# First block of a gated-recurrence and LoRA-expert kernel: another order on ScalarE and VectorE, statistics in pieces, Wo by feature group, the second block's projections by halves of K

**Profiler page.** The page is one execution under the profiler, slowest core; times in us unless marked ns, Lnnn a source line. Parts: engine busy times, 40 slices in busy tenths (PEclk is TensorE's granted clock), DMA queues, the critical chain, the costliest instruction groups (busy, mean ns, idle before and its releaser), DMA issues.

```text
span 524.6 us, 7248 instructions
## 1 busy us (share of the span) xinstructions
PE 515.6 (98%) x2598; PEld 440.6 (84%) x2598; DVE 416.8 (79%) x795; ACT 281.9 (54%) x620; POOL 56.0 (11%) x71
## 2 busy tenths in 40 slices
PE   7999899999999999999999999999999999999997
PEld 7878688898898888988889988889888888898887
DVE  7779997699668987789758997689966898678573
ACT  5686235521996149941699207973199623973020
POOL 3030210012000120002100020000300012000110
PEclk9999899999999999999999999999999999999999
DMA  7821040011301231012400114002140110000202
GB/s 260 324 99 43 0 161 0 33 69 46 135 2 41 81 121 40 1 42 81 161 0 1 61 62 160 1 1 102 26 156 1 41 73 8 1 1 2 80 1 80
DMA packets 15796, 34.07 MB, mean 65 GB/s; under 512 B 1680, under 2 KB 1680, under 8 KB 15632
## 3 DMA queue, kind: packets, MB, share of 16 engines
q1 hardware_dynamic: 15760, 33.61, 17.6%
HBM read 25.18 MB, written 8.42 MB: 64 GB/s over the span
## 4 chain that ended last, share of the span: by engine, by line
PE 88%; DVE 6%; DMA 3%; ACT 1%; issue 1%; SPq 0%; DVEq 0%; ACTq 0%
PE psum_m L899 10%; PE psum_m L900 10%; PE psum_m L901 10%; PE psum_f L899 5%; PE psum_f L901 5%; PE psum_f L900 5%; PE psum_i L900 5%; PE psum_i L901 5%; PE psum_i L899 5%; PE psum_g L900 5%; PE psum_g L899 5%; PE psum_g L901 5%; PE psum_t L899 3%; PE psum_t L901 3%; PE psum_t L900 3%; DMA x_seq<-in_x 2%
## 5 line engine op out<-in xcount | busy, mean ns | idle before, releaser
L899 PE MATMUL psum_m<-wffn_h,x2T_h 128*128 128x324 f32 x188 | 59.2, 315 | 0.0
L438 ACT ACTIVATE decay<-psum_f 128x512 f32<-128x512 f32 x32 | 18.6, 583 | 74.4 <-PE psum_f L901 73.9
L900 PE MATMUL psum_m<-wffn_l,x2T_h 128*128 128x324 f32 x188 | 58.3, 310 | 0.0
L901 PE MATMUL psum_m<-wffn_h,x2T_l 128*128 128x324 f32 x188 | 58.2, 310 | 0.0
L899 PE MATMUL psum_f<-xnT_h,wproj_h 128*128 128x512 f32 (+1 forms) x132 | 52.4, 397 | 2.3 <-DVE xnT_l L634 2.2
L901 PE MATMUL psum_f<-xnT_h,wproj_l 128*128 128x512 f32 (+1 forms) x132 | 51.7, 392 | 0.0
L900 PE MATMUL psum_f<-xnT_l,wproj_h 128*128 128x512 f32 (+1 forms) x132 | 51.7, 391 | 0.0
L899 PE MATMUL psum_g<-xnT_h,wproj_h 128*128 128x512 f32 x128 | 50.7, 396 | 0.3 <-DVE gate L667 0.3
L899 PE MATMUL psum_i<-xnT_h,wproj_h 128*128 128x512 f32 x128 | 50.6, 396 | 0.0
L900 PE MATMUL psum_i<-xnT_l,wproj_h 128*128 128x512 f32 x128 | 50.6, 395 | 0.0
L900 PE MATMUL psum_g<-xnT_l,wproj_h 128*128 128x512 f32 x128 | 50.6, 395 | 0.0
(11 more groups left out here) (182 smaller groups left out, 1246.4 us busy)
## 6 DMA issues: line engine op xcount, KB each, us to landing
x_seq<-in_x SPq DMA_DIRECT2D x7, 1024.0 KB, 5.4
xT<-in_xT SPq DMA_DIRECT2D x7, 1024.0 KB, 7.6
out<-outb SPq DMA_DIRECT2D x28, 256.0 KB, 2.0
stats_bc<-stats_row SPq DMA_DIRECT2D x7, 512.0 KB, 3.5
x_seq<-in_x SPq DMA_DIRECT2D x4, 256.0 KB, 3.3
x<-in_wo SPq DMA_DIRECT2D x1, 1024.0 KB, 6.2
out<-x SPq DMA_DIRECT2D x4, 256.0 KB, 2.0
x<-in_wproj SPq DMA_DIRECT2D x3, 256.0 KB, 4.0
```

The lines of the kernel that those rows point to most:

```text
L438: nc.scalar.activation(decay[:, :], bank[QF][:, :], ACT.Sigmoid).then_inc(s_decay, 1)
L899: nc.tensor.matmul(dst, lh, rh, start=start and t == 0, stop=False)
L900: nc.tensor.matmul(dst, lh, rl, start=False, stop=False)
L901: last = nc.tensor.matmul(dst, ll, rh, start=False, stop=stop and t == len(terms) - 1)
```

**Old kernel.**

- time, median of 3 runs: 526.24 us (525.94 to 526.51)
- the profiled execution's own time: 526.38 us
- its span in the profile: 524.6 us
- TensorE busy: 515.6 us (98%)
- VectorE busy: 416.8 us (79%)
- ScalarE busy: 281.9 us (54%)
- chain that ended last, share of TensorE: 88%
- TensorE's longest waits: for `xnT_l`; for `expert_no` (start); for `xn` at the norm before the experts: 2.2; 1.5; 1.1 in two
- TensorE's waits for `gate`; for `osq_part`: 0.3; 0.2

**Reference program.**

```python
xn = layernorm(x)
i_raw, f_raw, g = xn @ Wi, xn @ Wf, xn @ Wg
i = silu(i_raw) * sigmoid(-f_raw)
o = scan(a=sigmoid(f_raw), b=i)              # h[t] = a[t] * h[t-1] + b[t]
rms = o * rsqrt(mean(o * o) + 1e-5)
x = x + (rms * g_norm_weight * silu(g)) @ Wo
xn = layernorm(x)
w = top2(softmax(xn @ gate_w.T)), renormalised, times 16
x = x + xn @ W.T + sum_e w[e] * (xn @ A[e].T) @ B[e].T
```

**Patch.** The weights of feature chunk 3 of the expert layer are loaded into the tile `xn` and no longer into `stats_bc`, and their load is issued ahead of Wo's. The first block gets an own order of operations on ScalarE and on VectorE. The sums and squares for the next block's norm are spread in pieces over groups 1 and 2. The statistics are sent after group 2's `og_lo`, ahead of a part of the Wo split. At the end of the first block, VectorE makes the low part of the first half of `xT` before `mean_square` and before it applies the scale to the second half, and it makes that of the second half after the first residual. TensorE multiplies Wo by feature group, with a wait for each group, and takes f, i, g of the second block's group 0 by halves of K.

```diff
-        for area, ks in ((3, slice(0, 2)), (6, slice(3, 4)), (4, slice(2, 3))):
+        for area, ks, at in ((3, slice(0, 2), 0), (3, slice(3, 4), 2 * FW), (4, slice(2, 3), 0)):
...
-            load_group(G_WO)
-            for g in (G_FFN3, G_FFN2, G_B):
+            for g in (G_FFN3, G_WO, G_FFN2, G_B):
                 load_group(g)
...
+            def first_block(now, nxt):          # ScalarE
+
+                split_weights(G1)
+                split_weights(G2)
+                forget(now, 0)
+                put(now, 0)
+                split_weights(G3)
+                output_gate(now, 0)
+                square(now, 0)
+                split_weights(G_FFN01)
+                og_hi(now, 0)
+                forget(now, 1)
+                norm1_sums(None, nxt, (0, 1))
+                put(now, 1)
+                norm1_sums(None, nxt, (2, 3))
+                split_weights(G_FFN3)
+                output_gate(now, 1)
+                norm1_squares(nxt, (0,))
+                square(now, 1)
+                og_hi(now, 1)
+                forget(now, 2)
+                scale_wo((0, 1))
+                put(now, 2)
+                norm1_squares(nxt, (1, 2))
+                output_gate(now, 2)
+                square(now, 2)
+                norm1_squares(nxt, (3,))
+                og_hi(now, 2)
+                forget(now, 3)
+                scale_wo((2, 3))
+                put(now, 3)
+                split_weights(G_FFN2)
+                output_gate(now, 3)
+                square(now, 3)
+                og_hi(now, 3)
+                split_weights(G_B)
+                for k in range(2):
+                    t1_hi(now, nxt, k)
...
+            def first_block(now, nxt):          # VectorE
+
+                split_weights(G1)
+                split_weights(G2)
+                silu_i(now, 0)
+                scan(now, 0)
+                gated(now, 0)
+                split_weights(G3)
+                og_lo(now, 0)
+                silu_i(now, 1)
+                scan(now, 1)
+                gated(now, 1)
+                og_lo(now, 1)
+                split_weights(G_FFN3)
+                split_wo((0, 1))
+                silu_i(now, 2)
+                scan(now, 2)
+                gated(now, 2)
+                og_lo(now, 2)
+                norm1_send(nxt)
+                split_wo((2, 3))
+                silu_i(now, 3)
+                scan(now, 3)
+                gated(now, 3)
+                og_lo(now, 3)
+                squares_transposed(now)
+                norm1_centre(nxt, 0)
+                partial_sums(now)
+                norm1_apply(nxt, 0)
+                norm1_centre(nxt, 1)
+                t1_lo(nxt, 0)
+                mean_square(now)
+                norm1_apply(nxt, 1)
+                residual(now, 0)
+                t1_lo(nxt, 1)
+                residual(now, 1)
+                norm2_apply(now, 0)
+                residual(now, 2)
+                norm2_apply(now, 1)
+                residual(now, 3)
...
-                pe.wait_ge(s_wolo, NK)
-                pe.wait_ge(s_oglo, NK - 1)
-                for n in range(NT):
-                    product(bank_wo(n)[:, :], terms(n, range(NK - 1)), stop=False)
+                for k in range(NK - 1):
+                    pe.wait_ge(s_wolo, k + 1)
+                    pe.wait_ge(s_oglo, k + 1)
+                    for n in range(NT):
+                        product(bank_wo(n)[:, :], terms(n, [k]), start=k == 0, stop=False)
...
-                projection(now, 0, QF, half=1 if prev is None else None)
-                projection(now, 0, QI)
-                projection(now, 0, QG)
+                if is_block(now, 1):
+                    for ks in ((0, 1), (2, 3)):
+                        for q in range(3):
+                            projection(now, 0, q, ks=ks)
+                else:
+                    projection(now, 0, QF, half=1 if prev is None else None)
+                    projection(now, 0, QI)
+                    projection(now, 0, QG)
```

More of the change, by code:

```diff
@@ L243, in hgrn_lora_moe @@
         AREAS = [ap[:, :, :].rearrange("p n d -> p (n d)") for ap in (x1, x[1], xT, xn, outb, hw)]
-        AREAS.append(stats_bc[:, :, :, :].rearrange("p n s t -> p (n s t)"))
         GROUPS = []
@@ L259, in hgrn_lora_moe @@
         G1, G2, G3, G_FFN01, G_FFN3, G_FFN2, G_B, G_WO = range(3, 11)
-        for area, ks in ((3, slice(0, 2)), (6, slice(3, 4)), (4, slice(2, 3))):
-            group(area, flat(wffn_in[:, ks, :]), flat(wffn_h[:, ks, :]), flat(wffn_l[:, ks, :]))
+        for area, ks, at in ((3, slice(0, 2), 0), (3, slice(3, 4), 2 * FW), (4, slice(2, 3), 0)):
+            group(area, flat(wffn_in[:, ks, :]), flat(wffn_h[:, ks, :]), flat(wffn_l[:, ks, :]), at=at)
         group(5, wb_in, wb_h[:, :], wb_l[:, :])
@@ L471, in one_buffer, with norm1_sums @@
                     act.wait_ge(sem_done, NT * (b.j - 1) + before)
[L473 to L479, removed]
-                for n in range(NT):
+            def norm1_sums(prev, b, tiles=range(NT)):
+                if tiles[0] == 0:
+                    act.wait_ge(s_x[b.par], 16 * (b.tb + b.par))
+                    if prev is not None and not transposed_by_pe(prev):
+                        act.wait_ge(s_t2lo, NT * prev.j + NT // 2)
+                    elif prev is not None:
+                        act.wait_ge(s_xnT, 2 * (b.j - 1))
+                for n in tiles:
                     one_buffer(s_sum1, b, n)
@@ L483, in norm1_sums, with norm1_squares @@
                                          accum_out=sum1[:, n:n + 1]).then_inc(s_sum1, 1)
[L484 to L490, removed]
+                if tiles[-1] == NT - 1:
+                    act.wait_ge(s_sum1, NT * b.j)
+                    nc.scalar.activation(mv1[:, :, 0], sum1[:, :], ACT.Copy, scale=-1.0 / D).then_inc(s_nmean1, 1)
+            def norm1_squares(b, tiles=range(NT)):
+                if tiles[0] == 0:
+                    act.wait_ge(s_nmean1, b.j)
+                for n in tiles:
                     one_buffer(s_ssq1, b, n)
@@ L493, in norm1_squares @@
                                          accum_out=ssq1[:, n:n + 1]).then_inc(s_ssq1, 1)
-                act.wait_ge(s_ssq1, NT * b.j)
-                nc.scalar.activation(ve1[:, :], ssq1[:, :], ACT.Copy, bias=EPS, scale=1.0 / D).then_inc(s_ve1, 1)
+                if tiles[-1] == NT - 1:
+                    act.wait_ge(s_ssq1, NT * b.j)
+                    nc.scalar.activation(ve1[:, :], ssq1[:, :], ACT.Copy, bias=EPS, scale=1.0 / D).then_inc(s_ve1, 1)
             def expert_inputs(b):
@@ L522, in _ @@
                 first_t1_hi(n)
+            def first_block(now, nxt):
[35 more added lines that the diff above has]
+                    t1_hi(now, nxt, k)
             def step(prev, now, nxt):
                 if prev is None:
-                    split_weights(G1)
-                    split_weights(G2)
-                moves = prev is not None and not transposed_by_pe(prev)
+                    first_block(now, nxt)
+                    return
+                moves = not transposed_by_pe(prev)
                 for c in range(NK):
                     forget(now, c)
-                    if prev is None and c == 1:
-                        split_weights(G_FFN01)
                     if moves and c == 0:
@@ L539, in step @@
                         x2_moves(prev, c, (2, 3))
[L540 to L545, removed]
-                    output_gate(now, c)
[L547 to L552, removed]
+                    output_gate(now, c)
+                    if c == 3:
                         hw_hi(prev)
@@ L558, in step @@
                         t2_hi(prev, 3)
-                    if c == 2 and prev is None:
-                        norm1_squares(nxt)
-                    elif c == 2 and nxt is not None:
+                    if c == 2 and nxt is not None:
                         norm1_sums(prev, nxt)
                     square(now, c)
-                    if c == 0 and prev is None:
-                        norm1_sums(prev, nxt)
                     if is_block(prev, 0) and c == 0:
@@ L571, in step @@
                         x2_hi(prev, c)
-                    if prev is not None and c == 2:
+                    if c == 2:
                         expert_inputs(prev)
-                    if c == 2 and prev is not None and nxt is not None:
-                        norm1_squares(nxt)
-                    if prev is not None and c == 2:
+                        if nxt is not None:
+                            norm1_squares(nxt)
                         routing_weights(prev)
@@ L580, in step @@
                         t1_hi(now, nxt, k)
-                if prev is not None:
-                    act.wait_ge(s_hw, prev.j + 1)
+                act.wait_ge(s_hw, prev.j + 1)
             flow(step)
@@ L594, in split_weights, with split_wo @@
                 nc.vector.tensor_tensor(lo, raw, hi.bitcast(F32), ALU.subtract).then_inc(s_wlo, 1)
-            def split_wo():
```

(35 more changed lines are left out.)

**After the run.** Run time went down by 0.73%.

| | before | after |
|---|---|---|
| time, median of 6 runs | 526.38 us (525.27 to 527.26) | 522.22 us (521.85 to 522.44) |
| ratio, 95% interval | | 0.9927 [0.9912, 0.9943] |
| span of the profiled execution | 524.6 us | 520.6 us |
| TensorE's waits after 12 us: `xnT_l`, `gate`, `osq_part` | 2.2, 0.3, 0.2 | none |
| mean granted clock of that execution | 0.996 | 0.999 |

These are the waits of TensorE that the changed kernel has left (engine, tile and line, releaser: total us, times, longest). The first two lie in the first 12 us and the third behind 500 us, and before has all three too. (Before's 1.1 us for `xn` is of this kind: it lies in the first 12 us, at the norm of the kernel's first block, and not at the norm before the experts.) The wait of the earlier trace rows is gone.

The account below looks back on a forecast made before the run. TensorE, busy for 98% of the span, was taken to bound the kernel, so only its gaps and slow stretches could be won. 2.2 + 1.5 + 0.4 = 4.1 us, less new short waits: 526.2 - 3.9 = 522.3 us, range 521.3 to 524.4.

Parts of the forecast that it names:

- 2.2 us of wait: Between first block's Wo and second block's first projection, TensorE waits for the normalised input's low part: 2.2 us, all saved.
- 1.5 us of slow clock: Behind that gap the granted clock is 0.50, then 0.79, costing 1.5 us before 60 us; closing the gap saves it.
- smaller waits: TensorE's waits of 0.3 us for the gate and 0.2 us for the partial sums go; 0.4 us in the sum.
- less 0.2: Deduction from the 4.1 us sum, "a little for new short waits", leaving 3.9 us.
- The step that was incomplete: First block: sums moved behind group 1's forget gate end VectorE's idle 3.5 and 1.9 us; group 1 ends 4 us sooner.
- The step that counted twice: End of first block: first low part, no longer behind apply (1.22 us) and mean square (0.7 us), ready near 55 us.
- The rival of 527.5 us: Second low part behind a residual awaiting GpSimd's root stops TensorE mid-projections, clock falls, transposes delayed: 527.5 us; slower, chance 0.04.

**Why the prediction was right.**

**The main cause.** The changed kernel takes 522.22 us against 526.38 us because ScalarE no longer holds VectorE back in the first block. It is the order of work on ScalarE and VectorE in the four feature groups that does it, called the early order below. With the order at the end of the block and the second block's projections put back as they were, and this early order kept, the kernel took 521.94 us; with the early order alone put back to the old one it took 524.95 us. Two small parts of the change, Wo by feature group and the earlier load of one weight chunk, were in both of these kernels and were not tried by themselves. What they and the late part are worth together is bounded by that second kernel: 0.5 us against before beside it. With the old order of Wo and eight filler matmuls behind it, the first 36 Wo matmuls took 8.44 us, with the new order 8.40, so the order of Wo itself saves next to nothing. The new order lets VectorE begin group 1 at 26.8 us instead of 29.6, finish group 3 at 49.2 us instead of 51.3, and deliver the first low part of the second block's input before TensorE needs it at 57.0 us. TensorE's wait of 2.23 us there is gone, and so is the stretch at the lower of its two clock levels that followed it in before's profile.

**The terms of the sum.** Predicted were 2.2 us of wait, 1.5 us of slow clock and 0.4 us of smaller waits, less 0.2 (the text names 0.3 and 0.2 us of smaller waits, 0.5 in all, and the sum uses 0.4). Read from the two traces, the wait gave 2.23 us. The slow clock cost 1.54 us in before: the twelve matmuls of the second block's first f took 4.34 us, and 2.80 would be their time at the 0.233 us from start to start that they have at full clock. The whole rest of the changed kernel is only 1.34 us shorter, and 0.16 us of the difference is a seam where its first f begins its second half of K (starts 0.29 and 0.34 us apart instead of 0.233). The smaller waits gave 1.24 us and are the term that was undersized: 0.68 in feature group 2, where a listed wait of 0.3 us had hidden slower matmuls before and behind it, 0.41 at the partial sums of squares, listed as 0.2, and 0.15 between the end of Wo and the start of the listed wait for the low part. That makes 4.8 us. The changed kernel's profiled execution began its first projection 0.83 us later, in code that did not change, so the spans differ by 4.0 us, close to the 3.9 us forecast. That closeness is in part luck: the small waits were undersized by 0.8 us, and the late start of one execution hides it. The medians, which the forecast is about, differ by 4.2 us; why not by 4.8 is open.

**The clock term was an average of two cases.** The forecast took the 1.5 us from one profile, in which the clock had fallen, and its base of 526.2 us from three runs. In 67 executions of the kernel before, run beside the experiments, the clock fell in 28 (mean granted clock 0.996 or 0.997, medians of 526.3 to 526.7 us) and stayed in 39 (medians of 525.1 to 525.2 us). With the gap in the kernel before filled by eight extra matmuls, the clock fell in none of 12 executions and the time was 524.94 us, beside 525.19 us of before at full clock. So the idle gap before the second block is the cause of the slow stretch. The stretch is worth some 1.1 to 1.6 us, and it is paid in less than half of the executions. The size of the whole gain depends on that share: 4.2 us in the six-run comparison of the result, 3.5 us from the median of the 67 executions (525.8 us), 3.0 us from those with the clock up. The six runs of before include the three from which the forecast's base came, so this part of the agreement is no test; with the clock term at its share of 28 in 67 the sum would have had 0.6 us in place of 1.5. The Trainium skill, in "TensorE: Matmul & The Clock Gate", section "What's actually happening", says that a monitor sets the clock by how busy TensorE has lately been and that it runs freely, without a restart at the kernel's start. The runs agree as far as they go: the same gap of 2.2 us brings the lower clock in some executions of one program and not in others.

| kernel | TensorE's listed wait before or in the second block's first f | clock fell |
|---|---|---|
| before | 2.2 us | 28 of 67 |
| four kernels with part of the early order: sums moved alone, squares in pieces alone, the early order less either | 2.1 to 2.2 us | 20 of 40 |
| changed, but f, i, g of the second block over all of K | 2.7 us | 7 of 10 |
| changed, but groups 0 to 3 in before's order | 0.4 and 1.5 us | 0 of 10 |
| before, gap filled | 0.4 us | 0 of 12 |
| early order alone; the full change | none | 0 of 10 |

**The step that was incomplete: what held VectorE back.** The prediction named the next norm's sums, which ScalarE takes ahead of group 0's high part, expected group 1 to end 4 us sooner and the last low part of the gated output 2.5 us sooner, and said that groups 2 and 3 would then be paced by TensorE. In the changed kernel they are: ScalarE waits there for TensorE's products (0.65 us in group 2; 0.48 and 1.57 in group 3). Group 1 ends 3.4 us and that last low part 2.0 us sooner, in a span whose first projection started 0.8 us later. But the sums are only one of two brakes. ScalarE's timeline of before shows both, the sums behind a DMA and the squares ahead of group 2's own square (`inject`):

```profile
23.20 0.63 ACT L482 ACTIVATE h<-x_seq 128x512 f32<-128x512 f32 x1 [2.22 <-DMA x_seq<-in_x]
...
26.33 0.61 ACT L465 ACTIVATE ogT_h<-gate 128x512 fp32r<-128x512 f32 x1
...
27.80 1.28 ACT L388 ACTIVATE wffn_h<-xn 128x1296 fp32r<-128x1296 f32 x1
28.98 0.60 ACT L443 ACTIVATE value<-psum_i 128x512 f32<-128x512 f32 x1
...
38.08 0.74 ACT L492 ACTIVATE h<-x_seq,stats 128x512 f32<-128x512 f32 x1
...
41.60 0.61 ACT L459 ACTIVATE inject<-o 128x512 f32<-128x512 f32 x1
```

In the kernel before, with the sums alone moved behind group 1's forget gate, the time was 526.56 us against 526.40 us: the sums and the split of the first expert weights then both stood ahead of group 1's put gate (ScalarE's sigmoid of the i projection, which VectorE needs to begin the group), and it came no earlier than before. The full change also does that split (1.27 us) while ScalarE would wait for the next block's input, and takes two of the four sums behind the put gate. The second brake is the squares in one piece (four, 0.85 us apart) between group 2's gate and its own square. Cutting them alone in the kernel before gave 525.98 us, again nothing. Putting either one back into the early order that works lost the gain: 525.26 us with the squares in one piece and 526.77 us with the sums and the split as before. In the first, VectorE stood idle for 2.53 us in group 2 for that group's own square. Each brake is enough to make group 3 late, so both must go. That they are all there is was not shown: no kernel before with both taken away, and nothing else of the early order, was run.

**The step that counted twice.** The prediction said that the change attacks the gap twice, by the early order and by the low part ahead of the scale of the second half and the mean square. The second is not needed once the first is there (521.94 us without it). It also has a cost of its own: the second low part then stands behind a residual that waits for GpSimd's root (2.05 us). With f, i and g of the second block each over all of K instead of by halves, TensorE waited 2.7 us for it and the kernel took 526.09 us. The forecast had seen this: it put the second low part at 60.5 us and the need at 61.3 us. In the trace the low part ends at 61.2 us, and TensorE goes on there at 61.24 us with no listed wait, so the margin was next to nothing and not 0.8 us. What does come sooner is the first low part, at 55.2 us instead of 56.9.

**The other side.** The rival of 527.5 us said that TensorE would stop in the middle of the second block's projections, that the clock would fall there and that later residuals would delay the transposes. The stop is real, but not in the change as a whole: it comes when the early order is missing (1.45 us at the second half of K, 524.95 us, the clock fell in 0 of 10) or when the projections are not cut into halves of K (2.7 us, 526.09 us, the clock fell in 7 of 10). A delay of the transposes shows in neither list of waits, and neither kernel came to 527.5 us.

**What to carry to other kernels.**

When one engine is full for the whole span and another feeds it, follow the late operand back to the first idle time on its way, here VectorE's 3.5 and 1.9 us at the end of group 0 and the start of group 1, some 30 us ahead of the wait they cause. Look for every piece of side work that stands in the queue of the engine before it: two such pieces hide each other, and a trial of one of them alone says "no gain". A reorder that puts other work ahead of a critical operand must be paid for elsewhere, here by taking the second block's projections by halves of K; if an earlier part of the change already closes the gap, neither is needed.

**What the runs showed of the hardware that was not expected.**

- An idle gap of 2.2 us on TensorE was followed by the lower clock level in some executions of a program and not in others (28 of 67), which splits one kernel's times into two overlapping clusters whose medians lie 1.1 to 1.6 us apart. A profile of one execution shows one of the two.
- VectorE is slower while GpSimd splits weights (5.0 us from 23.06 us in the changed kernel, 4.8 us from 29.16 us in before). The low part of the gated output takes 1.38 us instead of 0.69 (24.24 us, changed kernel), the product with `inject` 1.12 us instead of 0.69 (30.33 us, before), and a scan 1.80 us instead of 1.28 (31.49 us, before). The product that reads `psum_i` keeps its 0.69 us in the same stretches. In before the product and the scan of group 1 fell into this time; in the changed kernel GpSimd's work ends before group 1's scan. What this alone is worth was not tried. The Trainium skill, in "GPSIMD Engine Reference", section "Specifications", states that GpSimd shares its SBUF interfaces with VectorE and contends with VectorE instructions that have two SBUF inputs; the low part and the product with `inject` are of that kind, and the trace agrees.
- The start of the same code moved by up to 0.83 us between kernels (first projection at 10.99 to 11.82 us), a fifth of the effect studied; ten executions, one of each kernel, do not say what moves it.
